# The expert bias: from an addition on VectorE to a one-row matmul with an eviction on ScalarE

## What was changed

The bias is loaded as one row of 512 numbers and not broadcast to 128 partitions. TensorE begins each expert tile with one more matmul, of a row of ones with the bias row, into the same accumulation. The task EV moves from VectorE, which added the bias as it evicted, to ScalarE, which copies the tile; within a slot it now stands ahead of XA.

```diff
-         "OP", "LN", "XA", "Y", "BA", "BE", "DM", "EV", "OQ")
+         "OP", "LN", "EV", "XA", "Y", "BA", "BE", "DM", "OQ")
...
-        ebr = sb("ebr", [P, 2, HID])
+        ebr = sb("ebr", [1, 2, HID])
...
-                sp.dma_start(ebr[:, s, :], exp_b[bass.ds(e, 1), :].broadcast_to([P, HID])).then_inc(l_e[s], 16)
+                sp.dma_start(ebr[:, s, :], exp_b[bass.ds(e, 1), :]).then_inc(l_e[s], 16)
...
+                    if t[0] == "EV":
+                        if n >= 2:
+                            act.wait_ge(s_ys[n % 2], 16 * (n // 2))
+                        nc.scalar.activation(yr[:, n % 2, :], m[:, 0:HID], ACT.Copy).then_inc(freed["E"], 1)
...
-                    if t[0] == "EV":
-                        if n >= 2:
-                            dve.wait_ge(s_ys[n % 2], 16 * (n // 2))
-                        nc.vector.tensor_tensor(yr[:, n % 2, :], m[:, 0:HID], ebr[:, n % 2, :],
-                                                ALU.add).then_inc(freed["E"], 1)
...
+                        mm(m[:, 0:HID], cst[0:1, C_ONE:C_ONE + P], ebr[:, n % 2, :], True, False)
                         for k in range(KT):
-                            last = mm(m[:, 0:HID], xgt[:, k, :], ew[:, n % 2, k, :], k == 0, k == KT - 1)
+                            last = mm(m[:, 0:HID], xgt[:, k, :], ew[:, n % 2, k, :], False, k == KT - 1)
```

More of the change, by code:

```diff
@@ L569, in _ @@
                         table("silu_and_others")
-                    job = {"TA": "T", "UA": "U", "XS": "X", "GA": "G", "XA": "XT", "BA": "B", "DX": "D"}.get(t[0])
+                    job = {"TA": "T", "UA": "U", "XS": "X", "GA": "G", "XA": "XT", "EV": "E", "BA": "B", "DX": "D"}.get(t[0])
                     if job:
@@ L809, in _ @@
                     n = ordinal(t)
-                    job = {"UC": "U", "XR": "XM", "RO": "RT", "EV": "E", "OM": "O"}.get(t[0])
+                    job = {"UC": "U", "XR": "XM", "RO": "RT", "OM": "O"}.get(t[0])
                     if job:
```

## What the kernel has to compute

```python
xn = _layernorm(x)
# branch 1
u, gate = split(xn @ W_in.T)
u = silu(causal_conv(u, conv_w) + conv_b)
dt, Bm, Cm = split(u @ Wx.T)            # each with an rms norm
delta = softplus(dt @ Wdt.T + dt_bias)
state = exp(delta * A) * state + (delta * u) * Bm     # step by step
y = (state . Cm + u * D_param) * silu(gate)
s = y @ W_out.T
# branch 2
selected = argmax(softmax(xn @ gate_w.T + gate_b))
g = silu(xn @ expert_w[selected].T + expert_b[selected])
out = x + s * g
```

## Where the time went without the edit

| | |
|---|---|
| measured | 586.66 us |
| span of the profiled execution | 587.6 us, mean granted TensorE clock 0.906 |
| VectorE busy | 540.8 us (92%) |
| TensorE busy (matmul) | 453.4 us (77%) |
| ScalarE busy | 356.6 us (61%) |
| GpSimd busy | 352.0 us (60%) |
| bias additions on VectorE | 15, starting between 122.1 and 304.9 us |

### Profiler output for the unedited kernel

One profiled execution on the slowest core, in us unless ns is written; L12 is line 12 of the kernel. 1 busy time (PEld: TensorE's weight loads), 2 busy tenths in 40 slices (PEclk: granted clock), 3 DMA queues, 4 the chain that ended last, 5 costly groups with the idle time before them and its releaser, 6 DMA issues. The chain is left out here.

```text
span 587.6 us, 6948 instructions
## 1 busy us (share of the span) xinstructions
PE 453.4 (77%) x2176; PEld 336.2 (57%) x2176; DVE 540.8 (92%) x509; ACT 356.6 (61%) x781; POOL 352.0 (60%) x181
## 2 busy tenths in 40 slices
PE   3979998969787999969766778688773574675975
PEld 2746856656554766646446656557563563563843
DVE  4756999999999999999999999999999999999982
ACT  1346567747867466657867657666965658574530
POOL 1203538857456376556558676775467698677680
PEclk9987798989899899989998799998988687889979
DMA  8569002745328870345018300030015221000010
GB/s 273 240 241 321 2 33 93 250 145 204 117 71 300 312 251 19 143 136 205 20 48 312 125 19 1 2 89 1 1 49 187 72 73 54 0 1 18 2 54 36
DMA packets 21476, 66.38 MB, mean 113 GB/s; under 512 B 2784, under 2 KB 3040, under 8 KB 19264
## 3 DMA queue, kind: packets, MB, share of 16 engines
q1 hardware_dynamic: 18336, 57.02, 27.8%
q0 software_dynamic: 2256, 8.13, 3.9%
q10 hardware_dynamic: 848, 0.79, 0.5%
HBM read 53.74 MB, written 12.19 MB: 112 GB/s over the span
## 5 line engine op out<-in xcount | busy, mean ns | idle before, releaser
L462 POOL TENSOR_TENSOR st<-st,cb 128x1024 f32<-128x1024 f32 x128 | 301.5, 2359 | 176.1 <-DVE st L701 155.7
L701 DVE TENSOR_TENSOR_SCAN st<-dA,st 128x1024 f32<-128x1024 f32 x128 | 291.3, 2275 | 2.9 <-ACT dA L539 2.8
L539 ACT ACTIVATE dA<-dl,ch 128x255 f32<-128x255 f32 x512 | 212.7, 464 | 114.0 <-DVE st L701 112.5
L693 DVE TENSOR_TENSOR st<-wp,bb 128x1024 f32<-128x1024 f32 x128 | 152.8, 1194 | 0.7 <-DMA bb<-bc_by_state 0.7
L889 PE MATMUL yp<-cst,st 128*128 128x128 f32 x1024 | 149.8, 307 | 4.1 <-POOL st L462 4.1
L889 PEld LDWEIGHTS yp<-cst,st 128*128 128x128 f32 x1024 | 139.3, 162 | 12.0 <-POOL st L462 5.5
L889 PE MATMUL yp<-cst,ud 128*128 128x128 f32 x64 | 15.3, 327 | 76.3 <-DVE ygt L857 76.1
L886 PE MATMUL mp<-shared,yd 128*128 128x256 f32 (+1 forms) x224 | 64.2, 441 | 9.7 <-ACT yd L622 5.5
L886 PE MATMUL mp<-xnt,wu 128*128 128x256 f32 x256 | 64.6, 412 | 1.0 <-ACT xnt L575 0.7
L886 PE MATMUL mp<-wg,xnt 128*128 128x512 f32 x128 | 59.7, 610 | 2.9 <-DVE fg L870 2.1
L886 PEld LDWEIGHTS mp<-shared,yd 128*128 128x128 f32 x224 | 44.3, 204 | 25.2 <-issue 12.7
(11 more groups left out here) (93 smaller groups left out, 325.8 us busy)
## 6 DMA issues: line engine op xcount, KB each, us to landing
shared<-in_exp_w SPq DMA_DIRECT2D x15, 1024.0 KB, 5.0
bb<-bc_by_state SPq DMA_DIRECT2D x16, 512.0 KB, 5.4
cb<-bc_by_state SPq DMA_DIRECT2D x16, 512.0 KB, 6.6
tokens_by_expert<-xr POOLq DMA_DIRECT2D x1, 3840.0 KB, 13.5
xg<-tokens_by_expert SPq DMA_DIRECT2D x15, 256.0 KB, 5.3
ebr<-in_exp_b SPq DMA_DIRECT2D x15, 256.0 KB, 5.3
expert_rows<-yr SPq DMA_DIRECT2D x15, 256.0 KB, 2.1
shared<-in_x SPq DMA_DIRECT2D x8, 256.0 KB, 9.0
```

The lines of the kernel that those rows point to most:

```text
L462: nc.gpsimd.tensor_tensor(st[:, q % R_STATE, :], st[:, q % R_STATE, :], cb[:, c * CW:(c + 1) * CW], ALU.mult).then_inc(cm_done, 1)
L539: last = nc.scalar.activation(dA[q % 2][:, n * STEPS + 1:(n + 1) * STEPS], dl[:, i % R_DELTA, 1:STEPS], ACT.Exp, scale=ch[:, j, at:at + 1])
L693: nc.vector.tensor_tensor(state(q), wp[:, (i % 2) * STEPS:(i % 2 + 1) * STEPS].unsqueeze(1).broadcast_to([P, NC, STEPS]), bb[:, c * CW:(c ...
L701: nc.vector.tensor_tensor_scan(st[:, q % R_STATE, :], dA[q % 2][:, :], st[:, q % R_STATE, :], 0.0, ALU.mult, ALU.add).then_inc(scan_done, 1)
```

## Measured

Change in run time: +0.85%.

The changed kernel takes 594.55 us (median of five, 592.7 to 594.66) and the kernel before, timed beside it, 587.77 us (median of five). The ratio is 1.0085, with a 95% interval of 1.0063 to 1.0108: slower by 0.85%, about 5 us (the two medians lie 6.8 us apart; the ratio with its interval is used from here on). The profiled execution spans 591.3 us (587.6 before).

The account below looks back on a forecast made before the run. VectorE was taken to set the pace where the change acts. Removed additions and waits (-12.4 us) plus late waits (+2.5) gave about -10 us: 577 us, 573 to 582.5 in 8 of 10 cases.

Parts of the forecast that it names:

- 0.45 us each, so 6.8 us in all: TensorE's 15 added bias matmuls of 128x512, priced from eight in a row that took 3.60 us.
- 27.8 us of idle TensorE in 187 us: TensorE's time left in the three expert-tile stretches, where it was busy for 51.36, 53.53 and 54.28 us.
- 10 to 12 for the shorter stretch: In the expert-tile stretches, VectorE's faster pace shortens the time TensorE has by 10 to 12 us.
- about 10 left: TensorE's idle time remaining in the expert-tile stretches, about 10 us, so a sum of states comes late now and then.
- The 2 to 3 us for late waits: VectorE waits for late sums of states, and evictions where ScalarE waits for a product ahead of exponentials: 2 to 3 us.
- the slower side: ScalarE or TensorE becomes the pace in the expert-tile stretches and the kernel gets slower; chance 0.05.
- Its case for that side: ScalarE, waiting for 15 products, makes each scan behind 1 us late; 15 us eat the 12.4, about 590 us.
- 0.68: VectorE's time in us for each of the 15 bias additions that the change removes.
- 10.2: VectorE's 15 bias additions taken away, 15 x 0.68 = 10.2 us, all said to lie on the path.
- the 12.4 that were counted: Gain on VectorE in us: 10.2 of bias additions and 2.2 of idling ahead of four for the product.
- VectorE did set the pace before: Where the change acts, VectorE bounds the kernel: 128 scans, 291.3 us of work, only 2.9 us idle ahead.
- the busy time to spare for the evictions: ScalarE, busy for 34.16 to 47.80 us in the expert-tile stretches, has room for 15 evictions, 8.9 us.

## Afterwards

### Why the prediction was wrong

The forecast was 577 us, 573 to 582.5, and faster with a chance of 0.87; the kernel became slower by 0.85% (594.55 us).

**The main cause: the bias matmuls cost TensorE some 17 us (an estimate from the rows below), in a part of the kernel where it had no more than that to spare.** With the 15 matmuls left out and ScalarE's evictions kept, the kernel took 583.1 us, against 594.6 us with them. With the matmuls left in but cut from 512 columns to 8 it took 583.4 us, so it is their time that costs. With the matmuls added to the kernel before and the eviction left on VectorE, the kernel became 1.09% slower (0.67% to 1.51%).

**The step that failed: "0.45 us each, so 6.8 us in all".** The prediction divided 3.60 us by eight. But the eight records were one expert tile, and the code gives such a tile four matmuls: in this kernel each float32 matmul shows as two records. The count of the records said so before, with 120 for 15 tiles of four:

```profile
L886 PE MATMUL mp<-shared,xgt 128*128 128x512 f32 x120 | 54.4, 596 | 0.1
```

At the high clock (granted 1.00, 2.4 GHz) the weight loads of a tile follow each other by 0.43 us in the kernel before:

```profile
194.83 0.19 PEld L886 LDWEIGHTS mp<-shared,xgt 128*128 128x128 f32 x1 [0.24 <-issue]
...
195.26 0.19 PEld L886 LDWEIGHTS mp<-shared,xgt 128*128 128x128 f32 x1 [0.24 <-issue]
```

By this spacing one matmul of 512 columns is 2 x 0.43 = 0.86 us, and 15 are 12.9 us. The rows of the tiles give more. At the high clock TensorE came to its next work 3.44 us after the start of a tile in the kernel before:

```profile
229.34 3.60 PE L886 MATMUL mp<-shared,xgt 128*128 128x512 f32 x8
232.78 1.04 PE L889 MATMUL yp<-cst,st 128*128 128x128 f32 x8
```

In the changed kernel it came to it after 4.59 us:

```profile
201.55 1.12 PE L885 MATMUL mp<-ebr,cst 1*128 1x512 f32 x2
202.60 3.70 PE L885 MATMUL mp<-shared,xgt 128*128 128x512 f32 x8
206.14 1.04 PE L888 MATMUL yp<-cst,st 128*128 128x128 f32 x8
```

That is 1.15 us more for most of the tiles (0.95 for three), or about 17 us for the 15, an estimate: two and a half times the 6.8 us of the prediction. Why a bias matmul takes more than 0.86 us isn't shown. A single row of weights doesn't make it cheaper: the records of the bias, with one row, averaged 662 ns, the four-matmul tiles' with 128 rows 632 ns.

The Trainium skill (TensorE: Matmul & The Clock Gate, "Wait — 56ns, not 53.3ns?") gives 215.7 ns from one matmul of 512 columns to the next at 2.4 GHz, in a part whose opening example is in bf16. This case's float32 records follow by 430 ns, twice that, and two make one matmul; for this kernel the measurement decides.

**What that did to the slack.** The prediction counted 27.8 us of idle TensorE in 187 us, took 6.8 off for the matmuls and 10 to 12 for the shorter stretch, and found about 10 left. With 17 in place of 6.8, nothing is left (27.8 - 17 - 10 to 12), for all places together. TensorE's idle time isn't where the work falls, so in places it became the pace: between 180 and 240 us it was busy for 59.86 of 60, part of that at the low clock.

**The 2 to 3 us for late waits were 14.** The prediction named this mechanism, ScalarE waiting in its order ahead of the next exponentials, but gave the slower side only 0.05. Its case for that side, each of 15 scans 1 us late and about 590 us, was near in sum, and for the reason that it gave. In the changed kernel ScalarE idles 29.8 us ahead of nine evictions, and VectorE's wait for exponentials between 115 and 320 us rises from 1.8 to 15.8 us, at seven scans. The Trainium skill (TensorE: Matmul & The Clock Gate, "Architectural detail: the array is 16× 32×32, not 1× 128×128") calls ScalarE's queue a strict FIFO. The trace agrees: ScalarE stood idle for 4.54 us ahead of an eviction, and the exponentials behind it started at 155.49, 0.50 us after it began.

The two halves of the change make each other worse. With the eviction on ScalarE and no bias matmuls the kernel was 1.07% faster, and with the bias matmuls and the eviction on VectorE 1.09% slower; together they cost 0.85% where the product would be nothing. The rows show two ways to this, and how much each gave isn't settled. While VectorE evicted, it alone stood waiting for a late product (8.1 us), and its wait for exponentials stayed at 2.4 us. With the eviction on ScalarE, a longer product also delays the exponentials and silus that stand behind. And in the profile of the changed kernel an eviction that came late left TensorE without work until its clock fell, which made one scan 3.80 us late (last section). With the matmuls kept, twelve of the fifteen evictions one slot later and one earlier within its slot, the kernel was 0.37% slower than before in place of 0.85%.

**The gain was also over-counted.** Each removed addition brought the scans forward by 0.60 us, not 0.68, so 15 are 9.0 us, not 10.2. And even without the matmuls the kernel took 583.1 us against 588.6: the 5.5 us measured (6.3 by the ratio) are about half of the 12.4 that were counted. Evictions still held back work there: VectorE waited 8.7 us for exponentials. How much of that rest is due to their place isn't settled: with the evictions moved in the same way and no matmuls it took 586.6 us, and TensorE then waited 13.2 us for banks, VectorE 4.9 us for TensorE.

On VectorE the account of the changed kernel's profile is this: 9.0 us of additions and 2.2 us of waits for the product went, 14.0 us of waits for exponentials and 2.0 us of other waits came, a loss of about 5 us.

What held: VectorE did set the pace before, ScalarE had the busy time to spare for the evictions, though not the place in its order, and one of them takes 0.594 us.

### What to carry to other kernels

Price a new matmul by the program's matmuls: divide a group's time by the matmuls that the code gives it, not by the records that the trace shows, since here each float32 matmul was two. An engine that is busy for nine tenths of a stretch is no free place for work from the bottleneck, above all where the bottleneck's own speed-up shortens the stretch as well. And before an eviction moves to an engine that feeds the bottleneck, look at what stands behind it in that engine's order and when the product will be ready; moving it later can hold its bank and turn the wait around.

### What the runs showed of the hardware that was not expected

A float32 matmul with one row of weights took as long here as one with 128 (662 ns a record against 632), and its columns counted: cut from 512 to 8, the same 30 records took 5.8 us of busy time, down from 17.4.

In the profile of the changed kernel TensorE's clock fell to its low level (granted 0.50, 1.2 GHz) in a gap of 2.1 us in which it did no work, and rose again only after 190 us. TensorE waited in that gap for an eviction on ScalarE to free a bank:

```profile
178.09 1.12 PE L888 MATMUL mp<-cst,xg 128*128 128x128 f32 x4 [2.14 <-ACT yr L621]
```

These are stretches of 2 us, with TensorE's busy time and the granted clock:

```profile
174.00:176.00 2.00, 1.10 (x4) 1.00 0.06 16
176.00:178.00 2.00, 0.00 (x0) 0.79 0.00 0
178.00:180.00 2.00, 1.92 (x9) 0.50 0.35 131
...
188.00:190.00 2.00, 2.00 (x3) 0.50 0.00 0
190.00:192.00 2.00, 2.00 (x9) 0.80 0.00 0
```

The eight records of the expert tile that followed took 6.59 us there and 3.70 us at the high clock, so the tile took 8.6 us rather than 4.7. ScalarE waited 7.03 us for it, VectorE 3.70 us for the exponentials behind, and that scan came 3.80 us late. In the profile of the kernel without the bias matmuls this scan lost nothing.

In this profile that one place is as large as the whole loss against the kernel before, whose last scan started 3.64 us earlier. Whether the clock fell there in the other executions too isn't shown; the mean granted clock of the five was 0.890 to 0.895, and that of the kernel before 0.887 to 0.907. The cost of the matmuls doesn't rest on it alone: the kernel with the matmuls and VectorE's eviction was profiled at a mean clock of 0.907, the kernel before at 0.906, and it was still 1.09% slower.
